# New written orders for four engines, and ring slots counted in each engine's own order

### What is the reference?

```python
def layer(x, cond, context):          # the four differ in biases, rope, gating
    h = norm(x) * gain1(cond) + shift1(cond)
    q, k, v = heads(h @ wq), heads(h @ wk), heads(h @ wv)   # rope on q, k in layer 0
    x = x + softmax(q @ k.T * dh ** -0.5) @ v @ wo + bo
    h = norm(x) * gain2(cond) + shift2(cond)
    q, k, v = heads(h @ wq2), heads(context @ wk2), heads(context @ wv2)
    x = x + softmax(q @ k.T * dh ** -0.5) @ v @ wo2 + bo2
    h = norm(x) * gain3(cond) + shift3(cond)
    return x + gelu(h @ w1 + b1) @ w2 + b2                  # gelu(gate) * up in layer 1
```

### What does the change do?

The four lists are written anew. The same groups of work stand in them, in another order and, for TensorE, in other PSUM banks (the digits behind a name). The Z names of TensorE's list hold 96 zero products for 262; 8 more stand ahead of the list in both kernels, so the program makes 104 for 270. Of those in the list, the old one has 103 in stages a to f, the new one 8. In most stages from the ff stage of layer 1 to the cross stage of layer 2 the old lists take block 1 ahead of block 0; the new ones take block 0 first. The slot of a probability tile is counted in ScalarE's order of E, that of a turned tile in ScalarE's order of T, and that of the maxima in VectorE's order of M.

```diff
 PE_TEXT = """
-Z606 qa000 Z601 ka001 ka012 xa003 ya004 qa105 ya010 ka101 xa102 ka113 qa015 Sa0041 ya100 ya112 qa113 va011 Sa2045
-xa113 Z602 va111 xa014 va000 Ta003 Ta102 Z613 Ta204 Z601 va100 Ta305 Sa4032 Wa004 Z603 Ra000 Ta404 Wa103 Sa0151 Oa00
-Ra100 Ta503 Sa6024 Oa10 Ta010 Ta115 Nb001 Z703 Wa203 Sa2115 Ra202 Ta603 Wa010 Ta704 Oa20 Ta212 Sa4110 Ta315 Z704
-Ra014 Z703 Sa6102 Wa301 Kb103 Ta415 Ta514 Ra301 Oa01 Wa110 Ta614 Oa30 Ta712 Wa211 Ra110 Kb005 Ra211 Vb104 Wa312 Oa11
...
-kg015 qg010 vg014 kg001 vg002 qg005 Z604 Sg0101 Sg4124 Z613 Tg013 Tg115 Sg2110 Tg412 Z601 Tg513 Z601 Sg6145 Wg010
-Tg212 Tg311 Sg2003 Wg214 Tg611 Tg715 Sg0040 Wg112 Tg201 Tg303 Wg315 Tg004 Sg6025 Rg013 Wg101 Tg100 Sg4042 Og01 Tg601
-Tg703 Wg005 Tg404 Z601 Tg500 Z601 Hh0152 Z605 Wg201 Wg304 qh010 Rg003 Z602 Sh0125 Sh2114 Og00 Z701 Th010 Z705 Th113
...
+qa010 ka011 qa002 ka003 xa014 va005 ya010 va011 xa004 ya002 qa113 qa104 va115 Sa0001 Sa0132 xa114 ka110 Ta011 Sa2043
+Ta100 xa105 Ta001 ka102 Sa2105 Ta111 ya102 Ta204 ya115 Wa011 Wa003 va102 Ta313 Nb000 Ta304 Ta211 Sa4052 Ra003 Z001
+Sa4101 Wa104 Wa112 Ta504 Ta410 Kb101 Sa6032 Ta515 Ta404 Sa6110 Oa00 Kb005 Ra102 Wa204 Wa210 Ta705 Ra201 Ta604 Ra212
+Oa10 Ra113 Ta610 Ta715 Wa304 Ra011 zb000 Wa315 Ra304 Oa01 Oa20 Oa30 Ra311 Oa11 Oa21 zb105 Oa31 Vb004 Z303 Hb0032 Vb101
...
+Tg211 Sg6134 Tg315 Wg010 Tg512 Tg714 Tg411 Hh0003 Wg115 Tg611 qh000 Wg213 Z201 Wg312 Sh2041 Rg010 Sh0035 Z204 Og01
+Th202 Th300 Z105 Th101 Hh0143 Wh202 Th005 Z002 qh010 Wh104 Z301 Sh0131 Wh305 Sh2102 Wh004 Z502 Rh005 Th114 Th311 Oh00
+Z201 Th012 Wh315 Wh114 Th213 Z103 Hi0010 Z402 Wh214 Wh015 Z302 Rh013 fi002 Oh01 fi104 Z503 Oi00 Hi0151 Oi10 Oi20 Oi30
...
 """
...
 ACT_TEXT = """
-c6 xa00 ya00 c7 ya01 c8 xa10 Ea10 Ea00 c10 ya11 c11 va01 ya10 Ea20 c12 xa11 va11 c13 va00 Ta00 Ea30 Ta10 Ta20 xa01
-va10 c14 Ta30 Ea40 c15 Ra00 Ta40 Ea50 c16 Ra10 Ea01 Ea11 Ta50 Ta01 Ta11 Ea60 c17 Ea70 Ra20 Ea21 Ta70 Ea31 Ta21 Nb00
...
+c6 xa01 c7 va00 c8 ya01 xa00 va01 ya00 c10 va11 Ea00 Ea10 Ea01 c11 Ta01 xa11 c12 Ta10 Ea11 Ta00 c13 c14 Ea20 Ea31 Ta11
+xa10 ya10 Ea30 c15 Ta20 Ea21 ya11 va10 Ta31 c16 Ta21 Ta30 Nb00 c17 c18 Ea50 Ra00 Ea41 Ea51 Ta50 Ea40 Ta41 c19 Ta51 c20
...
 """
...
 DVE_TEXT = """
-qa00 ka00 ka01 xa00 ya00 qa10 Ya00 ya01 ka10 Ya01 xa10 ka11 Ma10 Ma00 qa01 ya11 qa11 ya10 Ma20 va01 Ya10 xa11 Ya11
-m0.1 xa01 Ma30 va00 Ta00 x1 Ta10 Ta20 va10 Ma40 Da00 Ta30 Ma50 va11 Ra00 Da10 Ta40 Ma01 Ma11 Ra10 x2 Ma60 Ma70 Ta50
...
+qa01 ka01 x1 xa01 qa00 ya01 ka00 xa00 va00 Ya01 ya00 va01 qa11 Ya00 qa10 Ma00 Ma10 Ma01 xa11 m0.1 ka11 va11 Ma11 Ta01
+Ma20 Ta10 xa10 Ta00 ka10 Ma31 Ma30 ya10 Ma21 Ta11 ya11 Ya10 x2 Da00 Ta20 Da01 Ya11 va10 Ta31 Nb00 Ta21 Ma50 Ta30 Ma51
...
 """
...
 POOL_TEXT = """
-c6 Xa00 c7 c8 Xa10 m0.1 c10 c11 c12 c13 g1 Xa11 x3 Xa01 c14 c15 c16 c17 m1.0 c18 c19 c20 Pb00 c21 m1.1 c25 c26 Pb01
-c27 Xb00 m1.2 Xb10 g2 c28 Xb01 Xb11 c29 c30 c31 Pc00 c32 c33 c34 c35 Pc01 c36 c37 c38 Pd00 c39 c40 Pd01 c41 c42 c43
...
+Xa01 c6 c7 Xa00 m0.1 c8 c10 c11 x3 Xa11 c12 c13 Xa10 c14 c15 c16 c17 c18 c19 m1.0 c20 c21 m1.1 m1.2 c25 Pb00 c26 Pb01
+c27 c28 c29 Xb00 Xb10 Xb01 c30 Xb11 c31 c32 c33 g1 c34 Pc00 c35 Pc01 g2 c36 c37 c38 Pd00 c39 Pd01 c40 c41 c42 c43 m2.0
...
 """ 
 
@@ -253,8 +251,12 @@
 POWERS = positions(POOL_ORDER, "P", [x.format("P") for x in FIRST_NORMS])
 QUERIES_TURNED = positions(POOL_ORDER, "X")
 
-UNITS = {x: n for n, x in enumerate([x for x, _ in PE_ORDER if x[0] == "T"])}
-UNIT_NAMES = list(UNITS)
+EXP_UNITS = [x for x in ACT_ORDER if x[0] == "E"]
+TURNED_UNITS = [x for x in ACT_ORDER if x[0] == "T"]
+MAX_UNITS = [x for x in DVE_ORDER if x[0] == "M"]
+PROBS_AT = {x[1:]: n for n, x in enumerate(EXP_UNITS)}
+TURNED_AT = {x[1:]: n for n, x in enumerate(TURNED_UNITS)}
+MAX_AT = {x[1:]: n for n, x in enumerate(MAX_UNITS)}
 ROTATIONS = [x for x in DVE_ORDER if x[0] in "qkK" and x[1] in "ab" and is_group(x)]
 
 
@@ -549,8 +551,14 @@
         def place_names(st):
             return [name_of("p", st, q, tok) for q in range(2) for tok in range(TT if st.kind == "self" else 1)]
 
-        def unit_index(st, u, tok):
-            return UNITS[name_of("T", st, u, tok)]
+        def probs_index(st, u, tok):
+            return PROBS_AT[name_of("E", st, u, tok)[1:]]
+
+        def turned_index(st, u, tok):
+            return TURNED_AT[name_of("T", st, u, tok)[1:]]
+
+        def max_index(st, u, tok):
+            return MAX_AT[name_of("M", st, u, tok)[1:]]
 
         def rotation(name):
 
@@ -559,7 +567,7 @@
 
         def weighed(n):
 
-            _, st, u, tok = parsed(UNIT_NAMES[n])
+            _, st, u, tok = parsed(TURNED_UNITS[n])
             return name_of("W", st, u if st.kind == "cross" else u // 2, tok)
 
         def slot_of(c):
@@ -812,7 +820,7 @@
                 name = name_of("T", st, u, tok)
                 wait_taken(pe, *scores_at(st, u, tok))
                 wait_bank(name)
-                ring = UNITS[name] % PROBS
+                ring = probs_index(st, u, tok) % PROBS
                 for i in range(4):
                     n = P if st.kind == "self" else M
                     last = nc.tensor.transpose(bank(name)[0:n, i * P:(i + 1) * P], probs[:, ring, i * n:(i + 1) * n],
@@ -840,7 +848,7 @@
                 for x in range(4):
                     h = head_of(st, j, x)
                     u, at = place_of_head(st, j, x)
-                    ring = unit_index(st, u, tok) % TURNED
+                    ring = turned_index(st, u, tok) % TURNED
                     if st.kind == "cross":
                         last = product(o[:, x], [turned[0:M, ring, p, at * P:(at + 1) * P] for p in range(2)],
                                        [values_c[st.big][0:M, p, h, 0:e] for p in range(2)], True, True)
@@ -1056,25 +1064,26 @@
 
             def exponentials(st, u, tok):
 
-                n = unit_index(st, u, tok)
+                n, m = probs_index(st, u, tok), max_index(st, u, tok)
                 name, k = scores_at(st, u, tok)
                 if n >= PROBS:
-                    act.wait_ge(product_made, made(UNIT_NAMES[n - PROBS]))
+                    act.wait_ge(product_made, made("T" + EXP_UNITS[n - PROBS][1:]))
                 act.wait_ge(max_made, MAXIMA[name_of("M", st, u, tok)])
                 w = st.width
                 for r in range(st.per):
                     last = nc.scalar.activation(probs[:, n % PROBS, r * w:(r + 1) * w],
                                                 bank(name, k)[:, r * w:(r + 1) * w], ACT.Exp,
-                                                bias=neg_max[:, n % 4, r:r + 1], scale=1.0)
+                                                bias=neg_max[:, m % 4, r:r + 1], scale=1.0)
                 last.then_inc(bank_taken[bank_of(name, k)], 1)
 
             def high_turned(st, u, tok):
                 name = name_of("T", st, u, tok)
-                if UNITS[name] >= TURNED:
-                    act.wait_ge(product_made, made(weighed(UNITS[name] - TURNED)))
+                ring = turned_index(st, u, tok)
+                if ring >= TURNED:
+                    act.wait_ge(product_made, made(weighed(ring - TURNED)))
                 act.wait_ge(product_made, made(name))
                 n = P if st.kind == "self" else M
-                nc.scalar.copy(turned[0:n, UNITS[name] % TURNED, HI], bank(name)[0:n]).then_inc(turned_high, 1)
+                nc.scalar.copy(turned[0:n, ring % TURNED, HI], bank(name)[0:n]).then_inc(turned_high, 1)
 
             def high_heads(st, m, tok):
                 name = name_of("R", st, m, tok)
@@ -1341,10 +1350,10 @@
                     .then_inc(bank_taken[bank_of(name)], 1)
 
             def maxima(st, u, tok):
-                n = unit_index(st, u, tok)
+                n = max_index(st, u, tok)
                 name, k = scores_at(st, u, tok)
                 if n >= 4:
-                    _, old, old_u, old_tok = parsed(UNIT_NAMES[n - 4])
+                    _, old, old_u, old_tok = parsed(MAX_UNITS[n - 4])
                     wait_taken(dve, *scores_at(old, old_u, old_tok))
                 dve.wait_ge(product_made, made(name, k))
                 s = bank(name, k)[:, 0:st.per * st.width].rearrange("p (r w) -> p r w", r=st.per)
@@ -1354,7 +1363,7 @@
                 name = name_of("T", st, u, tok)
                 dve.wait_ge(turned_high, TURNED_HIGH[name])
                 n = P if st.kind == "self" else M
-                at = UNITS[name] % TURNED
+                at = turned_index(st, u, tok) % TURNED
                 low(turned[0:n, at, LO], bank(name)[0:n], turned[0:n, at, HI]).then_inc(bank_taken[bank_of(name)], 1)
 
             def divide_heads(st, j, tok):
```

More of the change, by code:

```diff
@@ L100 @@
 PE_TEXT = """
-Z606 qa000 Z601 ka001 ka012 xa003 ya004 qa105 ya010 ka101 xa102 ka113 qa015 Sa0041 ya100 ya112 qa113 va011 Sa2045
-xa113 Z602 va111 xa014 va000 Ta003 Ta102 Z613 Ta204 Z601 va100 Ta305 Sa4032 Wa004 Z603 Ra000 Ta404 Wa103 Sa0151 Oa00
-Ra100 Ta503 Sa6024 Oa10 Ta010 Ta115 Nb001 Z703 Wa203 Sa2115 Ra202 Ta603 Wa010 Ta704 Oa20 Ta212 Sa4110 Ta315 Z704
```

(47 more changed lines are left out.)

53 lines of the change are left out of this document (30 added, 23 removed).

### What does the profiler show before the change?

One profiled execution on the slowest core, in us unless ns is written; L12 is line 12 of the kernel. 1 busy time (PEld: TensorE's weight loads), 2 busy tenths in 40 slices (PEclk: granted clock), 3 DMA queues, 4 the chain that ended last, 5 costly groups with the idle time before them and its releaser, 6 DMA issues.

```text
span 404.4 us, 11561 instructions; the slowest of 8 cores (400.9 to 404.4 us)
## 1 busy us (share of the span) xinstructions
PE 366.3 (91%) x4364; PEld 264.7 (65%) x4364; DVE 312.5 (77%) x744; ACT 294.0 (73%) x729; POOL 173.8 (43%) x132
## 2 busy tenths in 40 slices
...
GB/s 148 307 260 113 192 218 64 156 106 66 299 106 190 203 131 165 153 220 120 2 1 2 3 53 110 208 51 2 2 106 2 2 2 1 3 2 2 2 2 26
DMA packets 11782, 38.43 MB, mean 95 GB/s; under 512 B 1303, under 2 KB 2768, under 8 KB 11728
## 3 DMA queue, kind: packets, MB, share of 16 engines
...
HBM read 37.42 MB, written 0.26 MB: 93 GB/s over the span
## 4 chain that ended last, share of the span: by engine, by line
PE 42%; DVE 19%; ACT 13%; POOL 12%; issue 7%; DMA 4%; SPq 2%; ACTq 0%; DVEq 0%; POOLq 0%
PE bank L585 9%; PE bank L587 7%; PE bank L586 7%; PE bank L818 5%; DVE turned L1159 5%; PE bank L665 5%; DMA staging<-in_w 4%; POOL ff_w L1532 4%; DVE neg_max L1351 4%; ACT probs L1066 4%; POOL self_w L1532 3%; POOL cross_w L1532 2%; PE bank L787 2%; PE bank L862 2%; PE bank L804 2%
## 5 line engine op out<-in xcount | busy, mean ns | idle before, releaser
L1066 ACT ACTIVATE probs<-bank,neg_max 128x256 f32<-128x256 f32 (+1 forms) x256 | 83.4, 414 | 14.3 <-DVE neg_max L1351 13.5
L1554 POOL TENSOR_TENSOR rstd<-var_eps,minus_half 128x1 f32<-128x1 f32 x24 | 13.2, 551 | 144.7 <-DVE var_eps L1171 142.8
L665 PE MATMUL bank<-zeros 128*128 128x512 f16 x270 | 73.5, 389 | 0.0
L1159 DVE TENSOR_TENSOR turned<-bank,turned 128x512 f16<-128x512 f32 (+1 forms) x96 | 63.9, 681 | 5.9 <-ACT turned L1077 5.5
L1351 DVE TENSOR_REDUCE neg_max<-bank 128x2 f32<-128x512 f32 (+1 forms) x96 | 57.0, 612 | 6.5 <-PE bank L804 2.2
L1077 ACT CAST turned<-bank 128x512 f16<-128x512 f32 (+1 forms) x96 | 54.6, 592 | 7.3 <-PE bank L818 6.8
L818 PE MATMUL bank<-ident,probs 128*128 128x128 f32 (+1 forms) x384 | 55.6, 278 | 1.9 <-ACT probs L1066 1.6
L1532 POOL TENSOR_TENSOR self_w<-staging,self_w 128x1024 f16<-128x1024 f32 x18 | 38.3, 2130 | 27.8 <-ACT self_w L934 27.3
L1532 POOL TENSOR_TENSOR cross_w<-staging,cross_w 128x1024 f16<-128x1024 f32 (+1 forms) x21 | 43.8, 2085 | 10.6 <-ACT cross_w L934 8.1
L818 PEld LDWEIGHTS bank<-ident,probs 128*128 128x128 f32 (+1 forms) x384 | 42.3, 143 | 8.9 <-ACT probs L1066 5.6
L1532 POOL TENSOR_TENSOR ff_w<-staging,ff_w 128x1024 f16<-128x1024 f32 x18 | 38.3, 2130 | 15.6 <-ACT ff_w L934 14.4
...
## 6 DMA issues: line engine op xcount, KB each, us to landing
...
```

Source lines behind the costliest of these rows:

```text
L665: nc.tensor.matmul(banks[b][:], zeros[:, 0:P], zeros[:], start=True, stop=True)
L1066: last = nc.scalar.activation(probs[:, n % PROBS, r * w:(r + 1) * w], bank(name, k)[:, r * w:(r + 1) * w], ACT.Exp, bias=neg_max[:, n % 4, ...
L1159: return nc.vector.tensor_tensor(o, src, high, ALU.subtract)
```

### How long did it take before?

| | |
|---|---|
| median of 3 runs | 407.12 us (406.19 to 408.39) |
| profiled execution, span of its slowest core | 404.4 us |
| cores of it | 400.9 to 404.4 us, mean clock 0.999 to 1.000 |
| TensorE busy (matmul) | 366.3 us, 91%, 4364 matmuls |
| VectorE busy | 312.5 us, 77% |
| ScalarE busy | 294.0 us, 73% |
| GpSimd busy | 173.8 us, 43% |
| weights read from HBM | 37.42 MB |

### What happened to the run time?

The edit saved 7.5% of the run time.

| | before | after |
|---|---|---|
| median | 407.38 us (406.19 to 408.39, 4 runs) | 376.72 us (376.22 to 376.92, 4 runs) |
| ratio | | 0.9249, 95% interval 0.923 to 0.9268 |
| profiled execution, span of its slowest core | 404.4 us | 374.4 us |
| mean granted clock of the cores | 0.999 to 1.000 | 0.977 to 0.995 |

The kernel is 30.7 us faster. The page after, parts 1, 2 and 4 and two groups of part 5 (line, engine, operation, out<-in, count | busy, mean ns | idle before, releaser). Line 1074 and line 673 are the groups of the earlier trace rows, and the chain stands beside the earlier trace rows.

The account below looks back on a forecast made before the run. The prediction held that no single engine bounds the kernel: the chain of waits hops between four engines, TensorE holding 42%. It summed 407.1 - 6 (zero products) - 3.5 (rings and orders) = 397.6, forecasting 398 us, between 387 and 410.

Parts of the forecast that it names:

- The zero products on the chain are worth 12 us, half of it returned, 6 us: Zero products at line 665, TensorE: the 166 removed hold 12 us of the chain; half counted, as covered waits remain: 6 us.
- The rings and orders take a quarter of ScalarE's 14.3 us of waits, 3.5 us: ScalarE's exponentials idle 14.3 us ahead of themselves, 13.5 us for maxima; new ring indices and orders save a quarter, 3.5 us.
- The clock may fall, 413 us: Rival: TensorE's clock drops from 2.4 to 1.2 GHz in the first six stages, ending at 413 us; slower overall 0.20.
- The 15 us: Clock rival's cost: a drop to 1.2 GHz over some 30 us of TensorE product work adds about 15 us.
- The new orders may place a wait worse: Milder rival: the new orders place a wait worse and give the 9.5 us back, 407 us; no chance of its own.

### Why the prediction failed: the orders were priced from one engine's wait, and apart from the zero products

The forecast was 398 us, between 387 and 410; the kernel took 376.72 us. The direction was right, the size was not.

The main cause is the new orders of the four lists, with the zero products out of them. In stages b to f TensorE hardly waits any more for a tile that is being evicted or normalised: its idle time and zero products there fell from 27.8 to 4.7 us, and these stages gave 20.6 of the 30.0 us by which the span shrank. The parts were measured apart. The old lists with 95 zero products for 262 took 409.7 us beside 408.4 us, the old lists with the new count of ring slots 409.0 us, and the new lists with 262 zero products put back 427.5 us. No part alone is faster; the gain stands in the orders and the thinning together. That the orders carry it is read from stages at full clock. In stage e (cross-attention of layer 1) the old order took 31.1 us with 15 zero products and with none, the new one 28.6 us with 18 and 25.8 us with none. In stage f (the feed-forward behind it) the old order took 19.6 us with 11 and with none, the new one 17.5 us with 3 and 17.2 us with none.

- *The zero products on the chain are worth 12 us, half of it returned, 6 us.* This step failed: alone, their thinning returned nothing. At equal clock it would have returned some 3 us, an estimate from the spans and clocks of all cores (401.9 to 399.0 us); the mean clock of the thinned kernel's cores was 0.978 for 0.993, and that took them back. In the old order the zero products mostly stood where TensorE had nothing ready: with fewer of them its waits in stages b to f grew from 7.5 to 18.3 us. In the new order they stand in the way: 18 of them lengthened stage e by 2.8 us, and 29 more lengthened stage g by 7.2 us at full clock. The prediction added the worth of the thinning to that of the orders, and the two are not separate sums.
- *The rings and orders take a quarter of ScalarE's 14.3 us of waits, 3.5 us.* This term was mis-sized, and it is where the forecast broke. ScalarE's idle time ahead of its exponentials did fall, from 14.3 to 9.6 us, but that was one engine's wait at one group. The room was TensorE's: the span less its busy time without the zero products, 404.4 - (366.3 - 73.5) = 111.6 us, which is now 374.4 - (337.4 - 31.9) = 68.9 us. The page held all three numbers. Of the 42.7 us, 12.7 went back, as matmuls other than zero products are busy 305.5 us for 292.8. Of these 12.7 us, about 10 fall in stages a and g to l, where the clock was 0.96 and 0.97.
- *The clock may fall, 413 us.* It fell a little: the page's row of clocks has 7 or 8 tenths in two early slices, one at three quarters of the span and two near the end, and the slowest core has a mean of 0.977. It cost little: stage k took 24.1 us on the slowest core at 0.86 and 22.2 us on a core at 1.00, stage h 20.9 us at 0.92 for 19.9. The 15 us were also worked out loosely: 30 us of product work at half the clock is 30 us more if it takes 30 us at full clock, and 15 us more only if it takes 30 us at the half. In stages a to f, where the list lost 95 of its 103 zero products, the clock stayed at 1.00 from stage b on, with TensorE busy 137.85 of 140.4 us. The Trainium skill, page "TensorE: Matmul & The Clock Gate", section "What's actually happening", says that the throttled state is the default and activity lifts it; stages b to f agree, as the clock stayed at 1.00 with 7 zero products in stage b and none behind it. In the old order the rival has more to it: there the thinning did lower the clock.
- *The new orders may place a wait worse.* They did not: at full clock no stage is longer than before. But how near that lies is the finding. With the power for rstd one or two items later in GpSimd's new list, in six hand-overs, the kernel took 392.3 us: 15.5 us of the gain gone, with TensorE waiting 12.0 us for normalised tiles where it had waited 0.4. With 24 value products up to two groups earlier in TensorE's new list it took 406.2 us: all but 1 us of the gain gone, and stage d alone went from 47.4 to 64.1 us, at a clock of 0.95.

The two last runs show where the gain is kept, not how it adds up: together they undo 45 us of 30.7. And repair does not work piecemeal: five powers moved ahead in GpSimd's old list, which had stood up to 3.5 us behind their variance, made the old kernel 4 us slower. Some 2 us of it stand at full clock, and stage g is the largest part, 2.8 us longer: VectorE's list there waited 2.45 us for a chunk that GpSimd had put off. The Trainium skill, page "TensorE: Matmul & The Clock Gate", section "Architectural detail: the array is 16× 32×32, not 1× 128×128", calls ScalarE and VectorE strict FIFO; this trace agrees, since rstd was ready at 248.15 us and VectorE idle until 250.50 us, yet it took the chunk's reduction first and xn only at 251.87 us.

Left open: how much of the gain is the new choice of PSUM banks, which came in TensorE's list with the order, how it splits between the engines' lists, and whether 262 zero products in other places of the new lists would cost less. No list of the four could be put in alone, as with any one of them, or any two or three, the engines would wait in a circle.
